# Attention chain of four layers on one core: segment rows written by engines, third key tile in one piece, other first queues, a shared exponential in the last quarter

**Profile.** One profiled execution on the slowest core, in us unless ns is written; L12 is line 12 of the kernel. 1 busy time (PEld: TensorE's weight loads), 2 busy tenths in 40 slices (PEclk: granted clock), 3 DMA queues, 4 the chain that ended last, 5 costly groups with the idle time before them and its releaser, 6 DMA issues.

```text
span 1273.6 us, 29288 instructions
## 1 busy us (share of the span) xinstructions
PE 1221.4 (96%) x11707; PEld 848.9 (67%) x11707; DVE 703.8 (55%) x1825; ACT 449.0 (35%) x876; POOL 218.3 (17%) x397
## 2 busy tenths in 40 slices
PE   7789999999999999999999999999999999998996
PEld 4467777776767677777777877766566566655553
DVE  1355656655656565555555546545565555566553
ACT  2134343534344444343434443323231313132231
POOL 2211111111111111110101000022231222222231
PEclk9999999999999999999999999999999999999997
DMA  7784443534454534443334343311230303020000
GB/s 233 177 182 119 118 108 93 125 74 118 102 127 104 138 84 111 98 121 99 75 92 113 94 111 76 77 36 42 47 83 18 82 12 89 15 50 1 14 2 10
DMA packets 153975, 110.50 MB, mean 87 GB/s; under 512 B 96200, under 2 KB 153736, under 8 KB 153840
## 3 DMA queue, kind: packets, MB, share of 16 engines
q1 hardware_dynamic: 123680, 76.10, 25.1%
q10 hardware_dynamic: 29632, 32.03, 8.6%
q0 software_dynamic: 528, 0.49, 0.3%
HBM read 46.34 MB, written 1.35 MB: 37 GB/s over the span
## 4 chain that ended last, share of the span: by engine, by line
PE 91%; DVE 2%; DMA 2%; ACT 2%; ACTq 1%; issue 1%; SPq 0%; POOL 0%; DVEq 0%; POOLq 0%
PE kv L1244 15%; PE kv L1095 13%; PE kv L1078 11%; PE scores L1149 9%; PE scores_t L1194 8%; PE o_acc L1229 8%; PE misc L1110 6%; PE kv L1070 4%; PE kv L1101 3%; PE kv L1089 3%; PE kv L1084 2%; PE misc L1115 2%; PE o_acc L1226 2%; PE misc L1172 1%; PE scores_t L1286 1%
## 5 line engine op out<-in xcount | busy, mean ns | idle before, releaser
L1448 ACT ACTIVATE probs<-scores_t 128x448 f32<-128x448 f32 (+1 forms) x336 | 233.3, 704 | 311.4 <-PE scores_t L1194 306.0
L1689 DVE TENSOR_REDUCE neg_max<-scores 112x2 f32<-112x154 f32 (+2 forms) x480 | 304.9, 663 | 53.0 <-PE scores L1149 52.3
L1244 PE MATMUL kv<-probs,gram 128*128 128x448 f32 (+1 forms) x480 | 202.6, 550 | 0.0
L1194 PEld LDWEIGHTS scores_t<-q_packed,k_packed 100*128 100x128 bf16 (+3 forms) x1920 | 126.5, 110 | 63.0 <-issue 25.7
L1149 PE MATMUL scores<-k_packed,q_packed 96*112 96x375 bf16 x640 | 159.1, 329 | 8.1 <-DVE neg_max L1689 6.9
L1194 PE MATMUL scores_t<-q_packed,k_packed 100*128 100x112 bf16 (+3 forms) x1920 | 149.7, 215 | 9.2 <-ACT probs L1448 6.3
L1750 DVE TENSOR_TENSOR gp<-kv,probs 128x448 f32<-128x448 f32 (+1 forms) x120 | 74.9, 624 | 106.3 <-PE kv L1244 105.7
L1972 POOL TENSOR_TENSOR gp<-gp 128x448 f32<-128x448 f32 x79 | 89.7, 1136 | 250.6 <-DVE gp L1750 250.6
L1932 POOL TENSOR_TENSOR k_parts<-k_rest,k_parts 128x367 bf16<-128x367 f32 (+3 forms) x96 | 71.1, 741 | 327.8 <-ACT k_parts L1348 325.5
L1244 PEld LDWEIGHTS kv<-probs,gram 128*128 128x128 f32 (+1 forms) x480 | 83.5, 185 | 65.5 <-issue 59.3
L1095 PE MATMUL kv<-wb_v,ctx 128*128 128x320 f32 (+2 forms) x384 | 121.6, 440 | 0.0
(11 more groups left out here) (177 smaller groups left out, 1463.0 us busy)
## 6 DMA issues: line engine op xcount, KB each, us to landing
k_packed<-k_parts SPq DMA_DIRECT2D x192, 187.5 KB, 3.6
ctx<-in_ctx ACTq DMA_DIRECT2D x32, 750.0 KB, 5.0
q_packed<-q_parts SPq DMA_DIRECT2D x186, 56.0 KB, 2.0
k_packed<-k_parts SPq DMA_DIRECT2D x192, 23.5 KB, 2.3
k_packed<-k_parts SPq DMA_DIRECT2D x192, 23.4 KB, 2.2
q_packed<-q_parts SPq DMA_DIRECT2D x186, 14.0 KB, 1.8
small_v_rep<-small_v ACTq DMA_DIRECT2D x16, 128.0 KB
wb_k<-in_S_k SPq DMA_DIRECT2D x3, 640.0 KB, 5.7
```

Source lines behind the costliest of these rows:

```text
L1194: last = mm(ST[which][0:r, j * SQ:(j + 1) * SQ], KP[u % 3][0:XROWS, h, 128 * c:128 * c + r], QP[u % 3][0:XROWS, h, :], start=True, stop=True)
L1244: m = mm(dst[0:r, 0:4 * SQ], GM[u % 3][j][0:rj, 128 * (i - j):128 * (i - j) + r], PT[gn % 3][0:rj, j, :], start=(j == 0), stop=(j == i))
L1448: nc.scalar.activation(PT_ALL[0:r, places[0]:places[-1] + 1:max(1, places[-1] - places[0]), c, :], ST_ALL[0:r, used[0]:used[-1] + 1, 0:4 * ...
L1689: last = v.tensor_reduce(MX[:, s * H + h:s * H + h + 2], SB_[0:SQ, :, t0:t1], AX.X, ALU.max, negate=True)
```

**Old kernel.**

| what | value |
|---|---|
| median of 3 runs | 1282.16 us (1279.4 to 1284.63) |
| profiled execution: time, span | 1275.49 us, 1273.6 us |
| busy in the span: TensorE, VectorE, ScalarE, GpSimd | 1221.4, 703.8, 449.0, 218.3 us |
| share of TensorE in the chain that ended last | 91% |
| TensorE busy in 0:20, 20:40, 40:60, 60:80 us | 11.83, 13.92, 17.28, 15.54 us |
| TensorE busy in 340:660 and 960:1240 us | 318.13, 270.94 us |
| ScalarE busy in 960:1240 us | 74.35 us |
| granted TensorE clock, whole span; in 40:80 us | 0.989; 0.91 |

**Computes.**

```python
B, S, C, T, HEADS, HD = 8, 112, 320, 375, 20, 16   # as the kernel's constants have them; context is 512 wide
q = heads(x @ Wq)                                   # (B, H, S, 16)
# layers 0 and 2: text tokens (77) and image tokens, two softmaxes, added
# layer 1: one long softmax, and one over 8 tokens with a mask from boxes
# layer 3: one long softmax, and one over 4 tokens; its scores also take
#          0.5 * cosine(probs @ text, ip tokens)
h = softmax(q @ heads(text @ Wk).T / 4) @ heads(text @ Wv)
h = h + softmax(q @ heads(ip @ Wk_ip).T / 4) @ heads(ip @ Wv_ip)
x = merge(h) @ Wo + bo + x
```

**Change tried.**

1. The third key tile was two entries of the plan (half of the matmuls each); it is now one. `tile_modes` gives the planner the array shape of each entry, and a change of shape costs 0.094 us in its simulation instead of 0.1 for a few kinds.
2. Where a unit has two small groups (layers 0 and 1), the second block of small probabilities is 128 wide instead of 32, padded with zeros; so the transposes and the matmul on it use the whole array.
3. The segment rows of `k_packed` are copied by VectorE (buffers 0 and 1, four copies each) and ScalarE (buffer 2, four copies) instead of three DMAs of GpSimd's queue. The loads of constants and the box mask come a unit later.
4. The queries of unit 0: heads 0 to 15 are issued by ScalarE's queue, heads 16 to 19 by SyncE's. Both of unit 1 are issued by ScalarE's queue. Before, ScalarE issued all of unit 0 and SyncE all of unit 1.
5. In layer 3 a group's first two chunks are one turn: eight matmuls into both score banks and one exponential of 896 columns; the third chunk is a turn of its own.

```diff
+def queue_of(u, last):
+    return "ACT" if u == 1 or u == 0 and not last else "SP"
...
-    return [(0, 128), (128, 8 * H)] if small_groups(u) == 2 else [(0, 4 * H)]
+    return [(0, 128), (128, 256)] if small_groups(u) == 2 else [(0, 4 * H)]
...
-    bursts = [(g,) for g in range(GROUPS)] if layer(u) == 3 else BURSTS
-    return [(groups, c) for groups in bursts for c in range(NT)]
+    if layer(u) == 3:
+        return [turn for g in range(GROUPS) for turn in ([(g, 0), (g, 1)], [(g, 2)])]
+    return [[(g, c) for g in groups] for groups in BURSTS for c in range(NT)]
...
     kind, i = PIECES[layer(u)][p]
+    if kind == "K" and i == 2:
+        return 1
     return 3 if kind == "K" and i < 2 and len(SEGS[layer(u)]) == 2 else 2
...
+def tile_modes(key):
+    _, kind, u, n = key
+    if kind in ("pv", "n", "X"):
+        return 32, 32
+    if kind == "kv":
+        what, i = PIECES[layer(u)][n[0]]
+        if what == "K" and i == 2 or what == "V" and i == 0 and two_segments(u):
+            return 64, 64
+    if kind in ("Q", "R") and n == 0:
+        return 128, 64
+    return 128, 128
...
-                narrow = key[1] in ("pv", "n", "X")
-                us += 0.1 * (narrow != mode)
-                mode = narrow
+                first, last = tile_modes(key)
+                us += 0.094 * ((first != mode) + (last != first))
+                mode = last
...
+                for n in range(4):
+                    add("DVE", "rows", k, n, 2.1, slots[0] + 20.0 + 42.0 * k + 5.0 * n, [("DVE", "segments", 0, 0), ("DVE", "q2", 0, 1)])
...
-                    for at in range(len(order) // 2 * part, len(order) // 2 * (part + 1)):
-                        which, k = order[at], order[:at].count(order[at])
+                    for at, which in enumerate(order):
+                        k = order[:at].count(which)
...
-        def pack_rows(engine, k, s):
-            engine.dma_start(KP[k][PROWS:XROWS, :, :],
-                         SEG[:, :].rearrange("p (o t) -> p o t", o=1).to_broadcast([4, H, T])).then_inc(s, 16)
+        def segment_rows(k, n):
+
+            return KP[k][PROWS:XROWS, 5 * n:5 * n + 5, :], SEG.rearrange("p (o t) -> p o t", o=1).to_broadcast([4, 5, T])
...
-                for which, g in zip(TURN_BANKS[n], probs_order(u, groups)):
+                for which, (g, c) in zip(TURN_BANKS[n], by_place(u, turn)):
...
+                p0, p1 = [(u * GROUPS + g) % 3 for g, _ in (turn[0], turn[-1])]
+                c0, c1 = turn[0][1], turn[-1][1]
+                probs = PT_ALL[0:r, p0:p1 + 1:p1 - p0, c0, :] if p1 > p0 else PT_ALL[0:r, p0, c0:c1 + 1, :]
+                nc.scalar.activation(probs,
                                      ST_ALL[0:r, used[0]:used[-1] + 1, 0:4 * SQ],
                                      ACT.Exp, scale=SCALE).then_inc(exp_done, 1)
...
+                    copy(*segment_rows(u, n)).then_inc(rows2_in, 1)
...
+                    v.tensor_copy(*segment_rows(u, n)).then_inc(rows_in, 1)
```

More of the change, by code:

```diff
@@ L47 @@
 QORDER = sorted(QPARTS)
+LAST_Q = (1, len(QPARTS) - 1)
 PAIRS = 4 * B // 2
@@ L132, in turn_of @@
 def turn_of(u, g, c):
-    return [g in groups and c == chunk for groups, chunk in turns(u)].index(True)
+    return [(g, c) in turn for turn in turns(u)].index(True)
 def turn_banks():
@@ L139, in turn_banks @@
     for u in range(UNITS):
-        for groups, _ in turns(u):
-            if len(groups) == 2:
+        for turn in turns(u):
+            if len(turn) == 2:
                 used = (0, 1)
@@ L189, in kv_us @@
     if kind == "K" and i == 2:
-        return passes(HALF, 2) + 0.1
+        return passes(HALF, NCK) + 0.2
     if kind == "K":
@@ L219, in fractions @@
         first, span = 0.14, 0.76
-        steps += [(first + span * (3 * groups[0] + len(groups) * (c + 0.5) - 0.5) / CHUNKS, "b", u, k)
-                  for k, (groups, c) in enumerate(turns(u))]
+        taken = 0
+        for k, turn in enumerate(turns(u)):
+            steps.append((first + span * (taken + 0.5 * len(turn) - 0.5) / CHUNKS, "b", u, k))
+            taken += len(turn)
         for g in range(GROUPS):
@@ L422, in unit_front @@
             q = pe("Q", pair, part, [2.0, 1.14][part], [past("DVE", "R", pair - B // 2, part), past("DVE", "R", pair - B // 2, 1),
-                                                        past("SP", "WQ", l), past("SP", "q", u - 1, len(QPARTS) - 1)])
+                                                        past("SP", "WQ", l), past(queue_of(u - 1, 1), "q", u - 1, LAST_Q)])
             plan.takes[q] = "misc"
@@ L428, in unit_front @@
                 plan.steps[q][4].append(("SP", "x", 0, 0))
-            one = follow("ACT", "q1", pair, part, [0.5, 0.41][part], [q, past("SP", "q", u - 1, len(QPARTS) - 1)])
+            one = follow("ACT", "q1", pair, part, [0.5, 0.41][part], [q, past(queue_of(u - 1, 1), "q", u - 1, LAST_Q)])
             rest = follow("DVE", "q1", pair, part, [0.55, 0.42][part], [one, past("DVE", "q2", pair - 1, part)])
@@ L434, in unit_front @@
         free = past("PE", "b", u - 3, last_turn(u - 3))
[L435 to L439, removed]
-        if u == 0:
[L442 to L446, removed]
+        packed = []
+        for half in range(2):
+            for r, part in enumerate(QORDER):
+                made = [("ACT", "q1", pair, 1), ("ACT", "q2", pair, 1), ("DVE", "q2", pair, 1)][part]
+                keys = past("SP", "k", u - 1, (piece_at(u - 1, 2), len(KPARTS) - 1)) if u % 2 and u > 1 else None
+                one = follow(queue_of(u, half), "q", u, (half, r), 0.63, [made, free, keys],
+                             then=[[14.0, 20.0], [20.0, 25.0]][u][half] if u < 2 else 0.0, moves=0.2)
+            packed.append(one)
+        if u == 0:
+            for k in range(2):
+                for n in range(4):
+                    add("DVE", "rows", k, n, 2.1, slots[0] + 20.0 + 42.0 * k + 5.0 * n, [("DVE", "segments", 0, 0), ("DVE", "q2", 0, 1)])
+            for kind, us, at, moves in (("left", 2.6, 55.0, 4.0), ("Sv", 1.2, 60.0, 5.4), ("x", 2.6, 65.0, 3.5), ("WO", 1.3, slots[1] + 20.0, 1.5)):
+                add("SP", kind, 0, 0, us, at, [packs[-1], packed[1]], "later", moves=moves)
         for n in range(TWOS):
-            s = pe("s", u, n, 0.316, [packed, packs[n // 8], ring("s", u * TWOS + n - 1)])
+            s = pe("s", u, n, 0.316, [packed[n // 8], packs[n // 8], ring("s", u * TWOS + n - 1)])
             us = sum(0.15 + 2 * (t1 - t0) / 960 for t0, t1 in SEGS[l]) + 0.17 * (small_groups(u) > 0)
@@ L498, in unit_back @@
         values = [("ACT", "v", u, p) for p, (kind, _) in enumerate(PIECES[l]) if kind == "V"][-1]
-        for k, (groups, c) in enumerate(turns(u)):
-            g = groups[-1]
-            b = pe("b", u, k, 0.21 * len(groups), [("ACT", "M2", u, 0), ring("b", TURN_CLEAR[turn_base(u) + k] - 1),
+        for k, turn in enumerate(turns(u)):
+            g, c = turn[-1]
+            burst = BURSTS[burst_of(g)] if l < 3 else (g,)
+            b = pe("b", u, k, 0.21 * len(turn), [("ACT", "M2", u, 0), ring("b", TURN_CLEAR[turn_base(u) + k] - 1),
                                      past("DVE", "H", u - 1) if k == 0 and not past_scores(u - 1) else None,
-                                     ("DVE", "Xt", 0, 0) if u == 0 and k == 0 else None])
+                                     ("DVE", "Xt", 0, 0) if u == 0 and k == 0 else None,
+                                     ("DVE" if u < 2 else "ACT", "rows", u, 3) if u < 3 and k == 0 else None])
             freed = []
-            for gn in [u * GROUPS + grp - 3 for grp in groups] if c == 0 else []:
+            for gn in [u * GROUPS + grp - 3 for grp, chunk in turn if chunk == 0]:
                 if gn >= L3 * GROUPS:
@@ L509, in unit_back @@
                     freed.append(("PE", "pv", gn // GROUPS, BURSTS[burst_of(gn % GROUPS)][-1]))
-            e = follow("ACT", "e", u, k, 0.2 + 0.38 * len(groups), [b] + freed)
-            burst = groups
+            e = follow("ACT", "e", u, k, 0.2 + 0.38 * len(turn), [b] + freed)
             if c < NT - 1:
@@ L593, in setup @@
         if i == 0:
-            add("POOL", "rows", 2, 0, 1.0, place["X", i, 0] + 1.0, [x, ("POOL", "rows", 0, 0)], "rows", moves=0.5)
+            for n in range(4):
+                add("ACT", "rows", 2, n, 1.8, slots[1] + 5.0 * n, [x])
     setup(0)
@@ L598, in make_plan @@
         if u == 1:
-            follow("DVE", "mask", 0, 0, 2.5, [("DVE", "s", 0, TWOS - 1)], then=1.0)
-            add("SP", "WQ", 1, 0, 1.8, slots[5] + 20.0, [("POOL", "rows", 2, 0)], "load", moves=2.0)
+            add("SP", "WQ", 1, 0, 1.8, slots[5] + 20.0, [("SP", "x", 0, 0)], "load", moves=2.0)
             add("SP", "WO", 1, 0, 1.2, slots[6] + 20.0, [("SP", "WO", 0, 0)], "load", moves=1.5)
@@ L622, in make_plan @@
         unit_front(u)
+        if u == 1:
+            add("POOL", "const", 0, 0, 6.0, 30.0, [("POOL", "k", 1, piece_at(1, 2))], moves=2.0)
```

(63 more changed lines are left out.)

**After the run.** Run time went down by 1.7%.

The changed kernel takes 1259.76 us (median of 4 runs, 1257.77 to 1261.12) where the kernel before, on the same chip, takes 1280.78 us (4 runs, 1279.13 to 1284.63). The ratio is 0.983, 95% interval 0.9803 to 0.9858: 21 us or 1.7% less. The profiled executions lie nearer to each other (spans 1273.6 and 1259.2 us), since the one of before was among the quickest of its kernel and the one of after the slowest of its four. Two executions among the experiments, of 1644.54 and 3096.61 us, were in a slow state and are left out of the ratios.

The account below looks back on a forecast made before the run. TensorE was taken to bound the kernel, with waits counting too at the start. Terms 7 + 3 - 1 - 1 gave about 8 us less, about 10 with the clock: 1272 us, range 1259 to 1284.

Parts of the forecast that it names:

- The third key tile: TensorE, most of 32 units: one piece instead of two saves a visit of about 0.14 us, 3 to 4 us less.
- The padding of the small block: TensorE, 16 units: a block padded to full width saves two visits of about 0.14 us each, 4 us less.
- The start: Start of the kernel: moving a third of the heads' query transfers to SyncE shortens TensorE's waits, 3 us less.
- half of the wait for value copies: Start, TensorE: half of the 6.4 us wait for value copies behind ScalarE's query issues should go, 3 us.
- the copies by VectorE: Start: new row copies go to VectorE, for whose maxima TensorE already waits 6.9 us; 1 us lost or nothing.
- a higher clock: Granted clock of 0.91 in 40:80: some more time saved if waits shrink there, taking about 8 us to about 10.
- The shared exponential: Layer 3: saves ScalarE 40 fixed costs, but a turn needs both banks; nothing gained, perhaps 1 us lost.
- the risk that was named: Last quarter: lost bank alternation costs 14 us in half of 40 groups; row copies delay first scores 8 us; about 1294 us.
- the 0.7 us of the forecast: Last quarter: length of one exponential, taken as TensorE's wait in half of the 40 groups if banks no longer alternate.

Follow-up runs that it names:

- the start alone: Kernel before with only the marks copied by VectorE and ScalarE, constants and box mask loaded later, queries of units 0 and 1 on other queues: 1272.84 us, ratio 0.9957.

**Why the prediction had the way right and half of the size.**

The forecast was about 10 us less, 1272 us; the kernel takes 1259.76 us, 21 us less. The main cause of the measured gain is the order that the build-time planner makes: with the third key tile as one entry together with costs that hold every change of shape, and nothing else changed, the kernel takes 1270.81 instead of 1279.59 us, 8.6 us by the ratio (0.9933, 0.9918 to 0.9948). That is the largest part, and it was forecast at 3 to 4. Of the 11 us that the forecast missed, about 5 are this, and about 4 to 6 appear only when the parts come together, which stays open in part (below). A unit is one layer of one batch element, 32 in all; waits are those of TensorE, from one trace of each kernel.

- **The third tile was counted as 3 to 4 us, by 0.14 us a visit in most of 32 units, at an order taken as given.** That is the step that failed. The work spared was about as large as forecast, though by luck: the price was too low (0.09 us into the tile's shape, by the distances 0.33 and 0.42 us of two score matmuls, where 0.05 was taken; about 0.19 us a visit), and the count too high (16 visits fewer, from 48 to 32, where 3 to 4 us at 0.14 are 21 to 29); 16 times 0.19 is 3.0 us. But spared work is not spared time, and the order is not given. With the halves put together in the old order TensorE had 2.3 us less work in units 2 to 24 in a stretch of the same length, and the kernel took 1279.59 against 1279.17 us. With the one entry and the old costs TensorE had 5.3 us less work from unit 2 to unit 30 and 5.4 us more waits, 1277.81 us in all. With the new costs as well the gain stayed: 7.8 us in that stretch, 1270.81 us in all. A saving on the busiest engine counts only if what comes behind it can come earlier, and here that is maxima of VectorE and exponentials of ScalarE, for which the order must leave time.
- **That a changed estimate moves work stood in no term of the sum.** The new costs alone, with no work spared, gave 4.5 us (ratio 0.9965, 0.9949 to 0.9981): waits fell from 12.31 to 9.36 us from unit 2 to unit 30, in the last quarter those for exponentials from 4.3 to 1.2.
- **The padding of the small block was forecast at 4 us, as two visits of 0.14 us in each of 16 units.** Right in size: alone 3.3 us (ratio 0.9974, 1.8 to 5.0 us). That the sum came out is luck: there is one visit of 0.27 us (the matmuls with 32 rows of weights took 0.92 us and take 0.65), and the transposes take 0.35 us with 32 columns and with 128.
- **The start was forecast at 3 us less for half of the wait for value copies, 1 us or nothing lost to the copies by VectorE, and some 2 us by a higher clock.** Alone it gave 5.5 us (ratio 0.9957, 3.8 to 7.2 us), so the size holds, but not the way to it. The wait for value copies all but went from the first 130 us (6.4 to 0.5 us), not by half, though ScalarE then also issues the queries of unit 1, behind which a copy still stands for 4.53 us in the changed kernel. Other waits came in its place, so up to unit 24 they fell by 2.6 us in all; 1.9 us of TensorE's work went with an order that the planner made anew. The clock gave nothing: 0.97 in the first 130 us in both traces. The eight copies of the marks took 1.13 us each, not 2.1 as planned, and lay where VectorE had time.
- **The shared exponential was forecast to gain nothing and lose perhaps 1 us.** In the changed kernel no run contradicts that: with single turns put back it takes 1255.53 us (ratio 0.9817, overlapping 0.983), and the last quarter is 0.6 us longer with the shared exponential than with single turns. Alone on the kernel before it cost 6.4 us (ratio 1.0050). That is the risk that was named, half as large, but the waits for exponentials, 6.0 instead of 4.3 us in the last quarter, explain only a part of it. An exponential of one chunk takes 0.55 us in the last quarter; the 0.7 us of the forecast is a mean over two widths.
- **What stays open.** Padding, start and planner multiply to 0.9974 x 0.9957 x 0.9933 = 0.9865; together, with single turns, they measure 0.9817, 6 us less. The three intervals cover part of it. About 2 us can be the clock (an estimate): the timed runs with single turns have a mean granted clock of 0.989 and those of the kernel before beside them 0.986, and among the runs of one kernel 0.001 more went with about 0.6 us less. The rest lies before unit 24, for from there on TensorE takes its work in the order of one entry with new costs alone, and the stretch from unit 24 to unit 30 takes 343.8 us with single turns and 343.7 us there. Two more things were not separated: which part of the new start pays, the queues or the copied marks; and whether truer costs make better orders, or this is one order that happens to be good, since each plan gives one order.

**What to carry to other kernels.**

Where a planner or a fixed list sets the order, a changed estimate is a change of the kernel by itself, and a spared instruction is worth what the next wait lets through: look at busy time and waits of the same work side by side, not at the busy time alone. Test a saving on the full engine once with the order frozen and once with the order made anew. A part that costs time alone (the shared exponential, 6.4 us) can cost less than can be measured in another order, so parts are tried in the order that they will have.

**What the runs showed of the hardware that was not expected.**

- A change of the array's shape is paid by the work ahead of it: two score matmuls hold the array 0.33 us before work of their own shape and 0.42 us before the third tile, and the profile shows no idle time there.
- Weights of 32 rows among weights of 128 cost 0.27 us a visit (0.92 against 0.65 us), a stationary of 32 columns in a transpose, ahead of a wait, nothing (0.35 us either way).
- A VectorE copy of 4 x 1875 bf16 takes 1.13 us, in the trace of the start alone.
